# A three-layer graph kernel: x as a float16 pair with a range check, 16 bits packed to a PSUM column, VectorE in pairs of steps, TensorE packs ahead of the product

## What was changed

x times the weights becomes two float16 parts scaled by 2^7 (129 columns with the ones), so that three tiles share a PSUM bank and `sum_x` drains three banks; GpSimd no longer splits the third part and instead sums the squares of the high parts, whose range joins the check. The packing puts 16 bits into one PSUM column, 32 columns per product, and one PSUM bank holds two steps. VectorE works through a pair of steps: four marks, one cast of 512 columns to uint16, one expansion of twice the width into four plane buffers. TensorE's order becomes: first pack of the next pair, first product, second pack of the next pair, second product; `turn_y` and `weigh_y` follow a first product. (Not shown: the powers of two with two bytes, the check's extra steps, waits renumbered.)

```diff
+PAIRS = NB * NB
+PARTS, PART_ROW = 2 * D + 1, 2 * D + 2
+Y_SCALE, X2_SCALE, X_SCALE = 2.0 ** 12, 2.0 ** 15, 2.0 ** 7
+LOWEST, HIGHEST = 1.0, 60000.0 ** 2
...
-        planes = sb("planes", [P, 2, TB, HALF], F8)
+        planes = sb("planes", [P, 4, TB, HALF], F8)
         parts_at = place()
-        parts = sb("parts", [P, N // P, PART_ROW], BF16)
+        parts = sb("parts", [P, N // P, PART_ROW], F16)
...
-        acc = [accx[:, 0:2, :], accx[:, 2:4, :], accy[:, :, :]]
+        acc = [[accx[:, 3, :], accx[:, 0, :]], [accx[:, 1, :], accx[:, 2, :]], [accy[:, 0, :], accy[:, 1, :]]]
...
+        def row_products(tile):
+            return accx[:, tile // 3, tile % 3 * PARTS:(tile % 3 + 1) * PARTS]
+        def bank_products(bank):
+            count = min(3, TB - 3 * bank)
+            return accx[:, bank, 0:count * PARTS].rearrange("p (t c) -> p t c", c=PARTS)
...
+                for k in range(NB):
+                    piece = 4 * (J * NB + k)
+                    count(piece)
+                    if J > 1 and k == 1:
+                        save_y(J - 1, 1)
+                    count(piece + 1)
+                    if J == 0 and k == 0:
                         save_x_turn(1)
-                    if J == 0 and h == 0 and 0 < k < NB - 1:
+                    count(piece + 2)
+                    if J == 0 and 0 < k < NB - 1:
                         save_x_turn(k + 1)
-                    if J > 1 and s < 2:
-                        save_y(J - 1, s)
-                    if J > 0 and s == TURN_STEP + 1:
+                    if J > 1 and k == 0:
+                        save_y(J - 1, 0)
+                    if J > 0 and k == TURN_PAIR + 1:
                         save_y_turn(J - 1)
-                    count(2 * (J * STEPS + s) + 1)
+                    count(piece + 3)
...
-                pool.wait_ge(own_drained, 2 * k + 2)
-                pool.tensor_copy(mid, tiles(rest[:, :])).then_inc(mid_split, 1)
-                pool.wait_ge(mid_split, k + 1)
-                pool.tensor_tensor(low, tiles(rest[:, :]), mid, ALU.subtract).then_inc(x_ready, 1)
-            for k in range(NB):
-                split_low(k)
+            def range_of(I):
+                high, sums = parts[:, I * TB:(I + 1) * TB, 0:D], tiles(square_of)
+                pool.wait_ge(x_ready, 2 * NB)
+                if I > 0:
+                    pool.wait_ge(ranged, 7 * I)
+                pool.tensor_tensor(sums, high, high, ALU.mult).then_inc(ranged, 1)
+                for n in range(6):
+                    width = D >> (n + 1)
+                    into = sums[:, :, 0:width] if width > 1 else norms2[:, I * TB:(I + 1) * TB].unsqueeze(2)
+                    pool.wait_ge(ranged, 7 * I + 1 + n)
+                    pool.tensor_tensor(into, sums[:, :, 0:width], sums[:, :, width:2 * width], ALU.add).then_inc(ranged, 1)
...
-                if J + s > 0:
-                    pe.wait_ge(pack_saved, J * STEPS + s)
+                if h == 0 and J + s > 0:
+                    pe.wait_ge(pack_saved, J * NB + s // 2)
                 pe.wait_ge(bits_ready, BITS)
                 pass_wait(pe)
                 for a in range(TB):
+                    at = (h * TB + a) * NV
                     for q in range(QH):
-                        mm = pe.matmul(ps_pack[:, a * NW:(a + 1) * NW], marks[:, h, q, a * P:(a + 1) * P],
+                        mm = pe.matmul(ps_pack[:, at:at + NV], marks[:, h, q, a * P:(a + 1) * P],
                                        pow2[:, q, :], start=q == 0, stop=q == QH - 1)
...
-                pe.wait_ge(planes_ready, J * STEPS + (s + 1))
+                pe.wait_ge(planes_ready, J * NB + (k + 1))
                 if J == 0:
-                    pe.wait_ge(x_ready, k + 1)
+                    pe.wait_ge(x_ready, 2 * k + 2)
                     if s == 0:
                         pe.wait_ge(ones_ready, 1)
                         pe.wait_ge(ident8_ready, 1)
-                elif k == 0:
-                    pe.wait_ge(x_saved, 2 * J - 1 + h)
+                elif s == 0:
+                    pe.wait_ge(x_saved, BANKS * J)
                 pass_wait(pe)
                 last = k == NB - 1
+                at = 2 * ((J * NB + k) % 2) + h
                 for a in range(TB):
                     for q in range(QH):
-                        mm = pe.matmul(row_products(J, h)[:, q, 0:PARTS], planes[:, h, a, q * P:(q + 1) * P],
-                                       parts[:, I * TB + a, 0:PARTS], start=k == 0 and a == 0 and q % 2 == 0,
+                        tile = 4 * h + q
+                        mm = pe.matmul(row_products(tile), planes[:, at, a, q * P:(q + 1) * P],
+                                       parts[:, I * TB + a, 0:PARTS], start=k == 0 and a == 0 and tile % 3 == 0,
...
+            def multiply(J, s):
+                mm = multiply_x(J, s)
+                if ORDERS[J][s // 2] < J:
+                    mm = multiply_y(J, s)
+                mm.then_inc(product_done, 1)
...
-            for J in range(NB):
-                for s in range(STEPS):
-                    if J * STEPS + s < ALL - 1:
-                        pack(*divmod(J * STEPS + s + 1, STEPS))
-                    mm = multiply_x(J, s)
-                    if ORDERS[J][s // 2] < J:
-                        mm = multiply_y(J, s)
-                    mm.then_inc(product_done, 1)
-                    if J == 0 and s < STEPS - 4:
-                        if s % 2 == 0:
-                            turn_x(s // 2 + 2)
-                        else:
-                            weigh_x(s // 2 + 2)
-                    if J > 0 and s == TURN_STEP:
-                        turn_y(J - 1)
-                    if J > 0 and s == TURN_STEP + 2:
-                        weigh_y(J - 1)
+            for g in range(PAIRS):
+                J, k = divmod(g, NB)
+                if g + 1 < PAIRS:
+                    pack((g + 1) // NB, 2 * ((g + 1) % NB))
+                multiply(J, 2 * k)
+                if J == 0 and k < NB - 2:
+                    turn_x(k + 2)
+                if J > 0 and k == TURN_PAIR:
+                    turn_y(J - 1)
+                if J > 0 and k == TURN_PAIR + 1:
+                    weigh_y(J - 1)
+                if g + 1 < PAIRS:
+                    pack((g + 1) // NB, 2 * ((g + 1) % NB) + 1)
+                multiply(J, 2 * k + 1)
+                if J == 0 and k < NB - 2:
+                    weigh_x(k + 2)
...
-            def save_pack(n):
-                J, s = divmod(n, STEPS)
-                dve.wait_ge(pack_done, n + 1)
-                dve.tensor_copy(bytes_of(J, ORDERS[J][s // 2], s % 2), ps_pack[:, :]).then_inc(pack_saved, 1)
-            def expand(n):
-                J, s = divmod(n, STEPS)
-                if n > 1:
-                    dve.wait_ge(product_done, n - 1)
-                    pass_wait(dve)
-                dve.wait_ge(pack_saved, n + 1)
-                words = words_of(J, ORDERS[J][s // 2], s % 2)
-                bits = planes[:, s % 2, :, :].bitcast(U32)
+            def save_pack(g):
+                J, k = divmod(g, NB)
+                at = (J * NB + ORDERS[J][k]) * 2 * TB * NW
+                dve.wait_ge(pack_done, 2 * g + 2)
+                dve.tensor_copy(packed[:, at:at + 2 * TB * NW].bitcast(U16), ps_pack[:, :]).then_inc(pack_saved, 1)
+            def expand(g):
+                J, k = divmod(g, NB)
+                at = (J * NB + ORDERS[J][k]) * 2 * TB * NW
+                if g > 1:
+                    dve.wait_ge(product_done, 2 * g - 2)
+                dve.wait_ge(pack_saved, g + 1)
+                words = packed[:, at:at + 2 * TB * NW].bitcast(U32).rearrange("p (a n) -> p a n", a=2 * TB)
+                first = 2 * (g % 2)
+                bits = planes[:, first:first + 2].rearrange("p v a c -> p (v a) c").bitcast(U32)
...
-                dve.tensor_copy(hi, ps[:, :, D:2 * D]).then_inc(high_split, 1)
+                hi, lo = (parts[:, I * TB + 4 * half:I * TB + 4 * half + 4, n * D:(n + 1) * D] for n in range(2))
+                dve.tensor_scalar(hi, ps[:, :, D:2 * D], X_SCALE, None, ALU.mult).then_inc(high_split, 1)
                 dve.tensor_tensor(tiles(x_top[:, I, :])[:, t], ps[:, :, 0:D],
                                   bias[:, :].unsqueeze(1).to_broadcast([P, 4, D]), ALU.add)
                 dve.wait_ge(high_split, 2 * k + 1 + half)
-                dve.tensor_tensor(tiles(rest[:, :])[:, t], ps[:, :, D:2 * D], hi, ALU.subtract).then_inc(own_drained, 1)
-            def sum_x(J, h):
-                ps = row_products(J, h)
-                zt = tiles(z[:, :])[:, 4 * h:4 * h + 4]
-                dve.wait_ge(product_done, products_until(J, h))
+                dve.scalar_tensor_tensor(lo, ps[:, :, D:2 * D], X_SCALE, hi, ALU.mult, ALU.subtract).then_inc(x_ready, 1)
...
+            def sum_x(J, bank):
+                ps = bank_products(bank)
+                first, count = 3 * bank, min(3, TB - 3 * bank)
```

(175 more changed lines are left out.)

24 lines of the change are left out of this document (8 added, 16 removed).

## What the kernel has to compute

```python
deg = clip(adj.sum(1) + 1, 1)
z = concat([x, (adj @ x + x) / deg], 1) @ L0_W + b
out = relu(z)
y = layernorm(x + out / max(norm(out), 1e-12))          # layer 0
u = y
for k in range(2):                                       # layer 1, two hops
    u = tanh(concat([adj @ u, u], 1) @ L1_W[k])
result = layernorm(y + u)
```

## Where the time went without the edit

| what | before |
| --- | --- |
| profiled execution, its span | 1169.29 us, 1167.4 us |
| TensorE products busy, weight loads busy | 1029.0 us (88%), 763.8 us |
| VectorE, ScalarE, GpSimd busy | 870.4, 550.4, 82.1 us |
| product of x (L575), x4096, 193 columns | 364.8 us |
| packing (L527), x4096: products, weight loads | 141.4 us, 130.3 us |
| product of y while adj is read (L598), x448 | 105.9 us |
| marks (L796) x256, cast (L802) x128 | 301.3 us, 88.5 us (691 ns each) |
| expansion while adj is read (L815), x1024 | 157.1 us |
| marks waited for the DMA of adj | 7.4 us |
| mean granted TensorE clock | 0.988 |
| DMA rate in the rows of 600 to 690 us | 369 GB/s |
| rate in 724 to 728 us, in 732 to 736 us | 395 GB/s, 0 GB/s |

### Its profile

One profiled execution on the slowest core, in us unless ns is written; L12 is line 12 of the kernel. 1 busy time (PEld: TensorE's weight loads), 2 busy tenths in 40 slices (PEclk: granted clock), 3 DMA queues, 4 the chain that ended last, 5 costly groups with the idle time before them and its releaser, 6 DMA issues. The chain is left out here.

```text
span 1167.4 us, 27660 instructions
## 1 busy us (share of the span) xinstructions
PE 1029.0 (88%) x11154; PEld 763.8 (65%) x11154; DVE 870.4 (75%) x2598; ACT 550.4 (47%) x600; POOL 82.1 (7%) x88
## 2 busy tenths in 40 slices
PE   4887768787788888889899999989999999999996
PEld 4787667777777777778787877736655554444443
DVE  4899997898888898888888788764545466666664
ACT  3678675875874874874884885302100000000000
POOL 2011010010010010001001001010000000000001
PEclk8999999999999999999999999989999999999998
DMA  9999998998998998998999899000000000000000
GB/s 331 383 385 368 370 389 328 410 407 317 397 404 324 385 408 320 389 405 331 375 408 372 325 408 387 2 1 1 1 1 1 1 1 10 10 10 10 10 10 20
DMA packets 87600, 274.69 MB, mean 235 GB/s; under 512 B 21936, under 2 KB 21936, under 8 KB 87472
## 3 DMA queue, kind: packets, MB, share of 16 engines
q1 hardware_dynamic: 84928, 272.27, 60.9%
q10 hardware_dynamic: 2544, 0.62, 0.2%
HBM read 270.78 MB, written 2.10 MB: 234 GB/s over the span
## 5 line engine op out<-in xcount | busy, mean ns | idle before, releaser
L357 ACT ACTIVATE signs<-raw 128x2048 uint8<-128x2048 uint32 x256 | 486.8, 1904 | 71.5 <-DMA raw<-in_adj 71.4
L575 PE MATMUL accx<-parts,planes 128*128 128x193 bf16 x4096 | 364.8, 247 | 0.0
L575 PEld LDWEIGHTS accx<-parts,planes 128*128 128x128 fp8e4 x4096 | 338.6, 98 | 0.2
L796 DVE TENSOR_SCALAR marks<-raw 128x2048 uint8<-128x2048 f32 x256 | 301.3, 1218 | 7.4 <-DMA raw<-in_adj 7.4
L527 PE MATMUL ps_pack<-pow,marks 128*128 128x64 bf16 x4096 | 141.4, 194 | 105.7 <-DVE marks L796 105.7
L962 DVE TENSOR_SCALAR ring<-packed 128x256 uint32<-128x256 uint32 (+1 forms) x864 | 174.6, 276 | 66.6 <-PE accx L674 41.8
L527 PEld LDWEIGHTS ps_pack<-pow,marks 128*128 128x128 fp8e4 x4096 | 130.3, 99 | 139.4 <-issue 139.2
L815 DVE TENSOR_SCALAR planes<-packed 128x128 uint32<-128x128 uint32 x1024 | 157.1, 227 | 4.4
L802 DVE CAST packed<-ps_pack 128x512 uint8<-128x512 f32 x128 | 88.5, 691 | 76.5 <-PE ps_pack L527 76.4
L674 PE MATMUL accx<-ring,x_pair 128*128 128x512 fp8e4 x640 | 139.6, 379 | 0.0
L674 PEld LDWEIGHTS accx<-ring,x_pair 128*128 128x128 f16 x640 | 62.7, 98 | 74.1
(11 more groups left out here) (103 smaller groups left out, 558.6 us busy)
## 6 DMA issues: line engine op xcount, KB each, us to landing
raw<-in_adj SPq DMA_DIRECT2D x256, 1024.0 KB, 8.1
out<-result SPq DMA_DIRECT2D x7, 256.0 KB, 2.6
zpart<-in_x SPq DMA_DIRECT2D x6, 256.0 KB, 9.9
zpart<-in_x ACTq DMA_DIRECT2D x2, 256.0 KB, 12.6
out<-result SPq DMA_DIRECT2D x2, 128.0 KB, 2.0
w_own<-in_L_gnn_W ACTq DMA_DIRECT2D x4, 16.0 KB, 8.0
w_own<-in_L_gnn_W SPq DMA_DIRECT2D x4, 16.0 KB, 6.9
bias<-in_L_gnn_b ACTq DMA_DIRECT2D x1, 32.0 KB, 8.1
```

Of the source, the lines that this page charges most:

```text
L357: act.activation(signs[:, piece % 2, :], raw[:, piece % SLOTS, :].bitcast(U32), ACT.Sign, accum_out=nonzero[:, piece:piece + 1]).then_inc( ...
L575: mm = pe.matmul(row_products(J, h)[:, q, 0:PARTS], planes[:, h, a, q * P:(q + 1) * P], parts[:, I * TB + a, 0:PARTS], start=k == 0 and a ...
L796: dve.tensor_scalar(out_ap.bitcast(U8), raw[:, piece % SLOTS, :], 1.0, 64.0, ALU.is_equal, ALU.mult).then_inc(marked, 1)
```

## A guess before measuring

The prediction took the VectorE-TensorE loop to set the pace while adj is read, with pairs without y becoming DMA-bound after the change. Sum: 1169 - 20 + 1 = 1150 us, range 1127 to 1172.

## Timing with the edit

The kernel now needs 0.92% more time.

The changed kernel takes 1180.24 us (median of 4, 1179.78 to 1180.43) beside 1169.39 us before in the same comparison: ratio 1.0092, 95% interval 1.0075 to 1.011. It is slower by 10.9 us, where 1150 was forecast. The profiled execution has a span of 1178.0 us, and its mean granted TensorE clock is 0.921 (0.988 before).

The account below looks back on a forecast made before the run.

Parts of the forecast that it names:

- rows of 83 to 90 us: While adj is read: rows at 83 us early and 90 late, about 706 us until the last block lands.
- The loop between VectorE and TensorE sets the pace, not the DMA.: Kernel before, while adj is read: the two engines' loop sets the pace; marks waited only 7.4 us for DMA.
- TensorE fills that time.: Kernel before: TensorE's pack, x product and y product fill the 5.45 us between pack starts; a pair costs 10.9 us.
- Product of x 1.8 us, cast 0.7, expansion 1.6, second pack 1.1.: Terms of the new loop per pair; x product down from 2.68 us, one cast per pair saving 0.69 us.
- The new loop is in series, "10.4 us with y, about 9.1 without".: New loop while adj is read: marks, packs, products, cast and expansion follow one another, 10.4 or 9.1 us per pair.
- Pairs without y become bound by DMA at 10.3 us.: New loop, pairs without a y product: the fastest DMA reading, 408 GB/s, allows 10.3 us per pair and bounds them.
- The product of own columns, about 6 us, stands between the two packs of a pair.: Once per row, this product of about 6 us separates a pair's two packs and gives back some gain.
- VectorE's drains of accx: In each row, three drains wait for the row's last product before the cast, giving back some gain; no separate size.
- The strongest way to the other side: Row starts: TensorE idles some 6 us, eight clock falls cost 4 us each, pairs gain nothing: about 1180 us; slower 0.14.
- the gain of 20 us: While adj is read: about 706 us until the last block has landed, in place of 726.
- After adj, the kernel before with 1 us more for the check.: After the last block lands: TensorE's work of before, with a slightly longer check, 1 us more.

## Afterwards

### Why the prediction was wrong

The main cause: the change leaves TensorE idle so often that its clock is halved for 171 of the 740 us in which adj is read (10 of 730 us before), and the products at half clock stand in VectorE's path. With TensorE's waits filled by products that nobody reads, and nothing else altered, the falls went from 39 to 9 and the time from 1180.24 to 1147.89 us (0.983 of before, 95% interval 0.9813 to 0.9846). Pairs of steps in which the clock was up in both took the same in both (18 pairs, 195.0 and 196.2 us); those in which it fell only without the idle products got shorter (25 pairs, 280.2 to 252.0 us). The forecast of 1150 us, with rows of 83 to 90 us, fits that kernel, whose rows 1 to 6 took 84.4 to 91.5 us; in the changed kernel they took 87.6 to 97.0.

- *"The loop between VectorE and TensorE sets the pace, not the DMA."* Right for the kernel before: pairs of steps took 10.9 us in nearly all of rows 1 to 7, and VectorE's marks waited 7.4 us for data in all.
- *"TensorE fills that time."* Right only where a product of y runs. In the other steps the same 5.45 us are VectorE's own round: marks 2.35, the wait for the pack 1.28, cast 0.69, expansion 1.1 up to the next marks. With a product of y the round is no shorter, so behind row 0 the cut of the product could shorten no pair of the old order (row 0 itself took 103.9 us with the cut alone, 106.4 without). With x in two parts and all else as before, pairs took 10.9 us as before where the clock stayed up and 11.3 where it fell, and the kernel got slower: 1174.47 us beside 1168.96 us (ratio 1.0043, 1.003 to 1.0057).
- *Product of x 1.8 us, cast 0.7, expansion 1.6, second pack 1.1.* Right at the full clock: 1.82, 0.69 and 1.71 us; the pack took 0.95.
- *The new loop is in series, "10.4 us with y, about 9.1 without".* This is the step that failed. These are terms at 2.4 GHz. (As listed they add up to 10.3 and 8.5 us.) With the waits filled by idle products, a pair of row 4 with a product of y took 10.3 us, and 15 of the 28 pairs without one 8.8 to 9.3. In the changed kernel the same pair of row 4 took 11.9 us, as its first product of x took 3.07 us in place of 1.82, and the 48 pairs behind the row starts averaged 11.07 us beside 10.91 before. The forecast counted on narrower products and shorter VectorE work, and did not ask what TensorE's longer waits do to its clock inside the rows.
- *Pairs without y become bound by DMA at 10.3 us.* Not seen: even with the waits filled, 15 of them took 8.8 to 9.3 us, and marks waited only 25.3 us for data in all.
- *The product of own columns, about 6 us, stands between the two packs of a pair.* The right place, the wrong size: with the clock up these products (`weigh_y`) took 3.7 us and the pair 12.3 us in rows 2 to 5, where it took 10.9 before. The forecast left out VectorE's share of the epilogue. Before, an operation of 0.7 us fitted into the wait of 1.28 us for the pack, and pairs took 10.9 us with it and without. In the new order marks follow marks: in row 3, with the waits filled, a pair with one such operation took 8.8 us and one with three 10.9, neither with a product of y.
- *VectorE's drains of accx (the PSUM banks of the product of x) "wait for the row's last product before the cast".* Right in direction, but given no size of its own. The seven first pairs of rows took 108.7 us beside 94.9 before. With the drains moved behind the cast and the expansion they took 94.4 us and the kernel 1161.39 us (ratio 0.9939, 0.9922 to 0.9956). That order is the second cost, and curing it alone also turns the sign; with both cures the kernel takes 1134.0 us (0.9694, 0.9677 to 0.9711).
- *The strongest way to the other side: about 1180 us by a fall of the clock at each row's start.* The right mechanism, with the wrong extent. It was priced at eight falls of 4 us each, beside pairs that gain nothing. Those two conditions together would make 1169 + 1 + 32, some 1202 us; 1180 comes out only if the gain of 20 us is kept. There were 39 falls, most of them inside rows. That the total is 1180 is chance.
- *After adj, the kernel before with 1 us more for the check.* It took no longer: from the first mark of the last pair to the end 436.0 us, beside 436.4 before.

The Trainium skill, "TensorE: Matmul & The Clock Gate", section "A second HAM failure mode: psum-queue depth-cycling", tells of a kernel in which short idle times between groups of products came often enough to make the clock swing between its two levels. The trace agrees: in the kernel before with only x in two parts, TensorE's longest wait for marks between 100 and 720 us was 2.5 us, and the clock fell 31 times while adj was read. The same page, section "Wait — 56ns, not 53.3ns?", gives the spacing of products as their columns over 2.4 GHz plus 2.5 ns, or over 1.2 GHz. For 32 products of 129 columns that makes an estimate of 1.80 and 3.44 us; the traces show 1.82 and 3.41.

### What to carry to other kernels

When a change takes work off TensorE in a loop that waits for another engine, price the loop at both levels of the clock, and compare TensorE's new busy share and waits with those of a stretch in which the clock held. Two measurements are cheap: the mean granted clock of the stretch, and a run with idle products in the waits, which shows what the clock alone is worth (here 32 us). Ask also which wait ends at the narrower instruction: here the product lost a third of its columns and the old loop, whose length was VectorE's round, gained nothing. And when steps are merged, ask which small work was hidden in the waits that the merging takes away.

### What was not expected of the hardware

The clock fell without any long idle time. Between 100 and 720 us TensorE waited for marks 60 times in the kernel before, 94 us in all and 2.4 us at most, and the clock held. With only x in two parts it waited 98 times, 158.5 us in all and 2.5 us at most, and the clock kept falling. Over 60 to 690 us TensorE was busy 529.65 us of 630 in the kernel before, with a mean clock of 1.00; 468.47 us with only x in two parts, with 0.92; and 457.20 us in the changed kernel, with 0.87. The busy time alone doesn't order the runs: with both packs of the next pair put ahead of both products, in the changed kernel, it was 460.62 us, and the clock 0.84.

In the changed kernel GpSimd's first operation on `stat` in a row (the `max` ahead of the power) took 2.28 us in the median where it took 0.24 us before. It now follows the sums of squares; with only x in two parts, where GpSimd makes no such sums, it took 0.24 us. Later in the row the second power took 1.7 us where it took 3.8 before, so some 2 us moved from one operation to another. VectorE's waits for the power right behind the `max` came to 1.9 us in the whole kernel. The cause was not tried.
